# Regrouping the tokens of an attention kernel: eight in a row instead of eight sixteen apart

**Profile.** The page is one execution under the profiler, slowest core; times in us unless marked ns, Lnnn a source line. Parts: engine busy times, 40 slices in busy tenths (PEclk is TensorE's granted clock), DMA queues, the critical chain, the costliest instruction groups (busy, mean ns, idle before and its releaser), DMA issues.

```text
span 3014.5 us, 50598 instructions; the slowest of 8 cores (2996.9 to 3014.5 us)
## 1 busy us (share of the span) xinstructions
PE 2865.3 (95%) x16993; PEld 1609.1 (53%) x17106; DVE 1838.7 (61%) x3112; ACT 1028.4 (34%) x1885; POOL 158.0 (5%) x292
## 2 busy tenths in 40 slices
PE   5799999888999998989999899999999999999999
PEld 2465566555567665766676344444444444444444
DVE  2688788864565665656665555555555655555653
ACT  1565566453323322333233222222222222222221
POOL 0111111110000000000000000000000000000000
PEclk8999999999999999999999999999999999999999
DMA  9887777476656565766667622222222222222122
GB/s 223 157 176 174 169 176 173 120 158 196 231 184 199 190 194 176 215 182 204 200 220 209 178 64 63 52 48 60 64 64 53 53 56 60 64 63 53 46 53 53
DMA packets 504615, 397.31 MB, mean 132 GB/s; under 512 B 353572, under 2 KB 398756, under 8 KB 503080
## 3 DMA queue, kind: packets, MB, share of 16 engines
q1 hardware_dynamic: 494376, 368.90, 44.4%
q0 software_dynamic: 9984, 25.17, 5.7%
HBM read 280.70 MB, written 83.90 MB: 121 GB/s over the span
## 4 chain that ended last, share of the span: by engine, by line
PE 56%; DMA 20%; DVE 11%; issue 6%; SPq 6%; ACT 1%; DVEq 1%; POOL 0%; ACTq 0%; POOLq 0%
PE P L1023 15%; PE P L1002 15%; PE P L1009 15%; DMA prep<-uT 4%; DMA prep<-gT 4%; DMA prep<-dT 4%; PE P L883 3%; SPq L448 2%; DMA x2r<-scr_x 2%; PE P L837 2%; PE P L855 2%; DVE psums L1377 2%; DMA scr_x<-hb 1%; PE P L942 1%; DVE prep L1382 1%
## 5 line engine op out<-in xcount | busy, mean ns | idle before, releaser
L1002 PE MATMUL P<-Gw,xqT 128*128 128x512 fp8e4 x2048 | 485.5, 380 | 12.4 <-DMA xqT<-xq 11.2
L1009 PE MATMUL P<-Uw,xqT 128*128 128x512 fp8e4 x2048 | 484.0, 379 | 0.0
L1746 ACT ACTIVATE sg<-P,gs 128x512 f32<-128x512 f32 x256 | 175.9, 687 | 831.2 <-PE P L1002 756.3
L942 PE MATMUL P<-PJ,hid 128*128 128x512 bf16 x2000 | 447.5, 381 | 2.5
L1023 PE MATMUL P<-Dw,pT 128*128 128x512 fp8e4 x2048 | 447.1, 379 | 0.0
L1718 ACT ACTIVATE hid<-P,fcb_s 128x256 bf16<-128x256 f32 x512 | 214.9, 471 | 456.0 <-PE P L855 444.8
L1534 DVE TENSOR_TENSOR pbuf<-sg,P 128x512 f32<-128x512 f32 x256 | 175.1, 684 | 294.3 <-PE P L1009 291.1
L1002 PEld LDWEIGHTS P<-Gw,xqT 128*128 128x128 bf16 x2048 | 200.6, 98 | 255.6 <-issue 15.4
L1009 PEld LDWEIGHTS P<-Uw,xqT 128*128 128x128 bf16 x2048 | 200.5, 98 | 242.1 <-issue 0.8
L1023 PEld LDWEIGHTS P<-Dw,pT 128*128 128x128 bf16 x2048 | 200.4, 98 | 241.6
L942 PEld LDWEIGHTS P<-PJ,hid 128*128 128x128 bf16 x2048 | 200.0, 98 | 235.8 <-issue 6.1
(11 more groups left out here) (119 smaller groups left out, 3016.7 us busy)
## 6 DMA issues: line engine op xcount, KB each, us to landing
prep<-gT SPq DMA_DIRECT2D x128, 256.0 KB, 3.7
prep<-uT SPq DMA_DIRECT2D x128, 256.0 KB, 3.7
prep<-dT SPq DMA_DIRECT2D x128, 256.0 KB, 3.7
xr<-x SPq DMA_DIRECT2D x32, 512.0 KB, 5.3
scr_x<-hb SPq DMA_DIRECT2D x32, 512.0 KB, 4.0
x2r<-scr_x SPq DMA_DIRECT2D x32, 512.0 KB, 6.7
xp<-x SPq DMA_DIRECT2D x32, 512.0 KB, 7.1
scr_x<-xp SPq DMA_DIRECT2D x32, 512.0 KB, 4.2
```

Source lines behind the costliest of these rows:

```text
L942: mm = t.matmul(out=bank[:], lhsT=hid[:, (kc + 16) % 32, 128 * j:128 * (j + 1)], rhs=PJ[:, kc, 512 * n:512 * (n + 1)], start=(kc == first) ...
L1002: mm = t.matmul(out=GB[n % 2][:], lhsT=xqT[i % 2][:, kc, :], rhs=Gw[:, kc, 512 * n:512 * (n + 1)], start=(kc == 0), stop=(kc == KC - 1))
L1009: mm = t.matmul(out=UB[n % 2][:], lhsT=xqT[i % 2][:, kc, :], rhs=Uw[:, kc, 512 * n:512 * (n + 1)], start=(kc == 0), stop=(kc == KC - 1))
L1746: a.activation(out=sg[k % 2][:], in_=(P[0], P[1])[n % 2][:], func=AF.Silu, scale=gs[i % 2][:]).then_inc(f_sg, 1)
```

**Starting point.**

| | us |
|---|---|
| median of 3 runs | 3,023.57 (3,018.39 to 3,077.82) |
| the profiled execution's own time | 3,016.03 |
| its span on the slowest core | 3,014.5 |
| PE (TensorE) busy | 2,865.3 (95%) |
| DVE (VectorE) busy | 1,838.7 (61%) |
| ACT (ScalarE) busy | 1,028.4 (34%) |
| queue q1 (all of SyncE's transfers) | 494,376 packets, 368.90 MB, 44.4% of 16 engines |

**Computes.**

```python
q = jax.nn.elu(q) + 1.0                    # B, H=16, N, 64
k = jax.nn.elu(k) + 1.0
kv = jnp.einsum('bhnd,bhne->bnde', k, v)   # summed over the heads of a token
qkv = jnp.einsum('bhnd,bnde->bhne', q, kv)
k_sum = k.sum(axis=1)
qk = jnp.einsum('bhnd,bnd->bhn', q, k_sum)
attn = qkv / qk[..., None]
attn = attn.transpose(0, 2, 1, 3).reshape(B, N, C)
attn = attn @ o_w.T + o_b
```

**Modification.** A group of 8 tokens is now 8 neighbours (tokens 8g to 8g+7 of a half) instead of tokens g, g+16, g+32 and so on. A row of a group is (parity of the head, token, pair of heads) instead of (head, token). With that:

- `Kst` and `Qst` are kept token by token with the 8 feature blocks innermost, and `elu` writes pairs of elements at a stride of 8 elements;
- the splits write `Kd` and `Qd` group by group, in runs of 64 elements (128 bytes) instead of 128 elements;
- the score matmuls read 128 contiguous columns instead of every 16th;
- the quotient reads and writes 512 contiguous elements instead of runs of 4;
- the remap to `amid` has runs of 64 elements instead of 128, and the output projection reads its weights tile `amid` at a stride of 8 elements;
- v is stored in runs of 512 elements instead of 64, and loaded in runs of 64 instead of 1,024, by four transfers instead of two.

```diff
 def v_store(c, j):
-    s.dma_start(out=scr_v[c % 2][j].rearrange("h t e -> t h e"),
-                in_=Vst[j][:, :].rearrange("t (h e) -> t h e", h=H)
+    s.dma_start(out=scr_v[c % 2][j].rearrange("r t x -> t r x"),
+                in_=Vst[j][:, :].rearrange("t (r x) -> t r x", r=2)
                 ).then_inc(v_st[j], 16)
 def v_load(c):
-        s.dma_start(out=Vg[:, 16 * j:16 * j + 16, :], in_=scr_v[c % 2][j].rearrange(
-            "h (t g) e -> (h t) g e", t=8)).then_inc(vg_in, 16)
+        for r in range(2):
+            s.dma_start(out=Vg[64 * r:64 * r + 64, 16 * j:16 * j + 16, :],
+                        in_=scr_v[c % 2][j, r].rearrange(
+                            "(g t) (f e) -> g (t f) e", t=8, e=64).rearrange(
+                            "g x e -> x g e")).then_inc(vg_in, 16)
 def head_split(dst, st, done):
             s.dma_start(out=dst[64 * th:64 * th + 64, :].rearrange(
-                "d (f r t) -> d f r t", r=2, t=128)[:, :, par, :],
-                in_=st[64 * par:64 * par + 64, :, 128 * th:128 * th + 128]
-            ).then_inc(done, 16)
+                "d (g r x) -> d g r x", r=2, x=64)[:, :, par, :],
+                in_=st[64 * par:64 * par + 64, 128 * th:128 * th + 128, :].rearrange(
+                    "d (g t) f -> d g (t f)", t=8)).then_inc(done, 16)
 # remap of the quotients
-                out=amid[(c - 1) % 2][64 * par:64 * par + 64, :, 128 * th:128 * th + 128],
-                in_=amidB[64 * th:64 * th + 64, par::2, :]
+                out=amid[(c - 1) % 2][64 * par:64 * par + 64, 1024 * th:1024 * th + 1024
+                                      ].rearrange("d (g x) -> d g x", x=64),
+                in_=amidB[64 * th:64 * th + 64, :, par, :]
 # scores
-                      lhsT=Kd[64 * th:64 * th + 64, g::16],
-                      rhs=Qd[64 * th:64 * th + 64, g::16],
+                      lhsT=Kd[64 * th:64 * th + 64, 128 * g:128 * (g + 1)],
+                      rhs=Qd[64 * th:64 * th + 64, 128 * g:128 * (g + 1)],
 # output projection
-    mm = t.matmul(out=bank[:], lhsT=amid[c % 2][:, kc, 128 * j:128 * (j + 1)],
+    mm = t.matmul(out=bank[:], lhsT=amid[c % 2][:, 1024 * j + kc:1024 * (j + 1):8],
 # elu
-        out=st[:, kk:kk + 2, :].rearrange("p a t -> p (a t)"),
+        out=st[:, :, kk:kk + 2].rearrange("p t a -> p a t"),
 # quotient
-        out=amidB[:, :, :].rearrange("p h (t g) -> p (h t) g", g=16)[
-            :, :, 4 * st:4 * st + 4],
-        in0=NUM[:, :].rearrange("p (g k) -> p k g", g=4),
-        in1=rec[:, :].rearrange("p (g k) -> p k g", g=4),
-        op=ALU.mult).then_inc(at_num, 1)
+        out=amidB[:, 4 * st:4 * st + 4, :, :].rearrange("p g r x -> p (g r x)"),
+        in0=NUM[:], in1=rec[:], op=ALU.mult).then_inc(at_num, 1)
...
 # the mask, made on the host
-    p = np.arange(128)[:, None] % 8
-    q = np.arange(512)[None, :] % 8
+    p = np.arange(128)[:, None] // 8 % 8
+    q = np.arange(512)[None, :] // 8 % 8
```

More of the change, by code:

```diff
@@ L58, in build_nc @@
               dscr("scr_d8", [INNER, D], FP8)]
-    scr_v = [dscr("scr_v0", [2, H, 128, 64], BF16), dscr("scr_v1", [2, H, 128, 64], BF16)]
+    scr_v = [dscr("scr_v0", [2, 2, 128, 512], BF16), dscr("scr_v1", [2, 2, 128, 512], BF16)]
     scr_x2 = dscr("scr_x2", [ttot, D], F32)
@@ L82, in build_nc @@
     Vst = [at("Vst%d" % j, 64 + 2 * j, [128, D], BF16) for j in range(2)]
-    Kst = at("Kst", 68, [128, 8, CX], BF16)
-    Qst = at("Qst", 72, [128, 8, CX], BF16)
+    Kst = at("Kst", 68, [128, CX, 8], BF16)
+    Qst = at("Qst", 72, [128, CX, 8], BF16)
     Kd = at("Kd", 76, [128, H * 128], BF16)
@@ L104, in build_nc @@
     rec = at("rec", 158, [128, 512])
-    amidB = at("amidB", 164, [128, H, 128], BF16)
-    amid = [at("amid%d" % b, 168 - 8 * b, [128, KC, CX], BF16) for b in range(2)]
+    amidB = at("amidB", 164, [128, 16, 2, 64], BF16)
+    amid = [at("amid%d" % b, 168 - 8 * b, [128, CX * KC], BF16) for b in range(2)]
     gacc = [at("gacc%d" % i, 0, [128, D], extra=FB + 4096 * i) for i in range(2)]
@@ L432, in v_store @@
                 if c >= 2 and j == 0:
-                    s.wait_ge(vg_in, 32 * (c - 1))
-                s.dma_start(out=scr_v[c % 2][j].rearrange("h t e -> t h e"),
-                            in_=Vst[j][:, :].rearrange("t (h e) -> t h e", h=H)
+                    s.wait_ge(vg_in, 64 * (c - 1))
+                s.dma_start(out=scr_v[c % 2][j].rearrange("r t x -> t r x"),
+                            in_=Vst[j][:, :].rearrange("t (r x) -> t r x", r=2)
                             ).then_inc(v_st[j], 16)
@@ L515, in _ @@
                         for th in range(2):
-                            s.dma_start(out=amid[(c - 1) % 2][64 * par:64 * par + 64, :,
-                                                              128 * th:128 * th + 128],
-                                        in_=amidB[64 * th:64 * th + 64, par::2, :]
+                            s.dma_start(out=amid[(c - 1) % 2][64 * par:64 * par + 64,
+                                                              1024 * th:1024 * th + 1024
+                                                              ].rearrange("d (g x) -> d g x", x=64),
+                                        in_=amidB[64 * th:64 * th + 64, :, par, :]
                                         ).then_inc(am_in[(c - 1) % 2], 16)
@@ L815, in attn_ND @@
                 if st == 0:
-                    t.wait_ge(vg_in, 32 * (c + 1))
+                    t.wait_ge(vg_in, 64 * (c + 1))
                 if a > 0:
@@ L1160, in v_evac @@
                     v.wait_ge(v_st[j], 16 * c)
-                v.tensor_tensor(out=Vst[j][:, 512 * n:512 * (n + 1)],
-                                in0=XB[xidx[("v", c, i)] % 3][:],
-                                in1=vb[:, 512 * n:512 * (n + 1)], op=ALU.add).then_inc(v_out, 1)
+                v.tensor_tensor(out=Vst[j][:, :].rearrange("p (r f e) -> p f r e", r=2, e=64)[
+                                    :, 4 * n:4 * n + 4, :, :],
+                                in0=XB[xidx[("v", c, i)] % 3][:, :].rearrange(
+                                    "p (f r e) -> p f r e", r=2, e=64),
+                                in1=vb[:, 512 * n:512 * (n + 1)].rearrange(
+                                    "p (f r e) -> p f r e", r=2, e=64),
+                                op=ALU.add).then_inc(v_out, 1)
             def elu(c, k):
@@ L1174, in elu @@
                 v.scalar_tensor_tensor(
-                    out=st[:, kk:kk + 2, :].rearrange("p a t -> p (a t)"),
-                    in0=Eb[U % 2][:], scalar=1.0, in1=Rb[U % 2][:],
+                    out=st[:, :, kk:kk + 2].rearrange("p t a -> p a t"),
+                    in0=Eb[U % 2][:, :].rearrange("p (a t) -> p a t", a=2), scalar=1.0,
+                    in1=Rb[U % 2][:, :].rearrange("p (a t) -> p a t", a=2),
                     op0=ALU.min, op1=ALU.add).then_inc(kq_out, 1)
```

**Forecast.** It took TensorE to bound each attention chunk, with a second loop close behind. Contiguous scores were to gain 36 us and added packets and later transfers to give back 24, leaving 12: 3,011 us, between 2,976 and 3,052.

**Outcome.** Run time went up by 3.0%.

| | before, us | after, us |
|---|---|---|
| median | 3,021.86 (4 runs) | 3,114.06 (4 runs, 3,111.97 to 3,214.22) |
| the profiled execution's own time | 3,016.03 | 3,115.63 |
| its span on the slowest core | 3,014.5 | 3,114.1 |
| DVE busy in the span | 1,838.7 | 2,021.4 |

The change made the kernel 1.030 times as long (95% interval 1.027 to 1.032). The prediction was 3,011 us, 2,976 to 3,052.

A forecast was written before the change was run, and what follows sets the result against it.

The forecast's parts named there:

- what comes: Attention transfers: about 6,400 more packets a chunk on top of 11,760, giving back two thirds of the gain, 24 of 36 us.
- DMA then stands near 0.9: Attention chunks: small packets at 15 to 20 ns add 5 to 7 us of all 16 engines, raising DMA from 0.75.
- So TensorE bounds a chunk: Attention chunks of 256 tokens: TensorE, busy 36.67 of 38.00 us, sets the chunk's length, with a second loop close behind.
- 36 us from the scores: Attention score matmuls: contiguous operands save 0.6 us a step, 2.4 us a chunk, 36 us in 15 TensorE-bound chunks.
- close behind: Attention's second loop: quotients on VectorE, remaps through SyncE's queue, store of x2, then VectorE's centering, which waits for it.
- The quotient: VectorE in attention: falls from 0.94 us to the mask product's 0.68 us, about 1.2 us of VectorE a chunk.
- The way to the other side: Attention: DMA engines saturate, v and x2 store come late, chunks grow 2 us: 3,050 us; slower by over 2% had 0.15.

**Why the prediction was wrong.**

The main cause of the slowdown: `elu` on VectorE. The change lets it write its bf16 results one element into each 16 bytes, and that operation, on 128x512 elements, went from 689 to 2,451 ns. It runs 8 times in a chunk, 14 us of VectorE, where VectorE had only 6 us free; the chunk grew from 38.0 to 44.4 us, and over 15 chunks that is 96 us against 92 measured. Shown from both sides: with this write alone made contiguous again the changed kernel took 0.998 times the time before; with this write alone made strided the kernel before took 1.030 times, as much as the whole change. With the layout of the change kept and neighbouring pairs written instead of single elements, `elu` took 688 ns and the kernel 1.000 times the time before.

**The step that failed: "what comes".** The prediction set a gain of 36 us on TensorE against 24 us given back, and what was given back was the added packets and the transfers that they delay, nothing else; the write of `elu` stood in it at nothing, without a reason, and cost 14 us of VectorE a chunk. It named the stride that TensorE loses and never the one that VectorE gains, although the change takes a stride of 32 bytes from the read of the scores and puts one of 16 bytes into the write of `elu`. The profile before held a warning: eight strided score matmuls took 1.10 us where eight contiguous ones of the same columns took 0.41, and the quotient with runs of 4 elements took 0.94 us in the chain where a contiguous product took 0.68. Both say that strided access costs here, and neither was carried over to `elu`.

**"DMA then stands near 0.9": mis-sized.** The prediction gave each added packet 15 to 20 ns and so the 16 engines 5 to 7 us more in a chunk. (Its own factors, 6,400 packets at that price over 16 engines, give 6 to 8 us, and no row shows the rate at which it took the large packets out.) The packets did come, 36,424 in two chunks instead of 23,520, but the time of all of them only went from 694 to 724 us of one engine, under 1 us more of all 16 in a chunk. In the packets' own records of those two chunks one of 256 bytes took 20.7 ns on average before, and one of 128 bytes 12.3 ns after. And v's store, now in runs of 1,024 bytes, took 50 us instead of 106. The prediction added packets at a fixed price and left out that the old ones became cheaper with their bytes. With `elu` contiguous and the same packets in a chunk of 37.6 us, the DMA share stood at 0.75, as before. The Trainium skill, "DMA: Bandwidth & Descriptors", section "Why small descriptors are slow (HBM only)", states that transfers from SBUF to SBUF don't suffer the penalty of small descriptors. The trace agrees in the main: the same bytes took 1.2 times as long in packets of 128 bytes as in packets of 256, though v's loads, from DRAM, are among those of 128. Whether the packets cost the kernel anything at all is not shown: the changed kernel with `elu` contiguous took 0.998 times the time before (0.996 to 1.000), the kernel before with the contiguous scores alone 0.9956 (0.9935 to 0.9978), and these intervals overlap.

**"So TensorE bounds a chunk", 36 us from the scores: mechanism right, term too large.** The prediction took 0.6 us off each of four steps of score matmuls in a chunk, 36 us over 15 chunks. A score matmul fell from 420 to 228 ns, and TensorE's busy time in a chunk by about 2 us (36.0 to 33.9 us on average over seven chunks, with the scores alone contiguous). Yet that kernel gained 0.44% (0.22 to 0.65), 13 us. The prediction had seen the second loop "close behind", over the quotients, their remaps to `amid`, the store of the x2 rows and VectorE's centering of later rows, which waits for that store, and still took the whole 36 us as a gain before it let the packets give some back. Where two loops are nearly as long, speeding one up gives at most their difference, and 13 us are 0.9 us a chunk. What exactly holds the chunk at 37.5 us once `elu` is mended stays open: with neighbouring pairs written, putting the store of x2 ahead of the remaps took VectorE's wait for it from 17.0 to 2.8 us in seven chunks of one core, and the time stayed at 1.001 times that before; TensorE's waits for the remaps and for the load of v rose by 14.2 us in those chunks.

**The quotient: right.** The prediction had it fall from 0.94 to 0.68 us and gave that 1.2 us of VectorE a chunk (four times 0.26 us are 1.0). It fell from 1,034 to 683 ns in the changed kernel with `elu` contiguous, 1.4 us a chunk; in the change itself it took 735 ns.

**Where it would have been right by luck.** With `elu` contiguous the changed kernel took 0.998 times the time before, about 6 us less, well inside the range. But what kept the rest of the 36 us was not the 5 to 7 us of DMA time a chunk that the prediction gave back for the packets: their measured time grew by under 1 us, and the contiguous scores alone, without any new packet, already lost 23 of the 36.

**The way to the other side: right direction, wrong cause.** The prediction's strongest way to a slowdown was 3,050 us through saturated DMA engines. The time was 3,114 us, and the DMA share fell from 0.75 to 0.63.

**What to carry to other kernels.**

When a layout changes, list every operand that touches the tile, with its innermost step before and after, for each engine, and price the ones that become strided as carefully as those that become contiguous: here one stride was taken out of the scores' read and another came into `elu`'s write. If one must stay, order the loop so that neighbouring elements are written together: here pairs at a stride of 16 bytes cost 688 ns and single elements 2,451. And before crediting a gain to the busiest engine, look for the loop of waits that is nearly as long; it sets the most that can be had.

**What the runs showed of the hardware.**

- VectorE, bf16 results, 128x512: 689 ns contiguous, 688 ns in pairs at a stride of 16 bytes, 2,451 ns in single elements at that stride. ScalarE paid far less for its smaller stride: `Eb`, bf16 in single elements at a stride of 4 bytes, took 548 ns a 128x256 block, against 474 ns contiguous.
- TensorE's weight load from `amid` at a stride of 16 bytes took 144 ns instead of 98, and that was hidden: the matmuls of 512 columns behind it stayed at 379 ns.
- A DMA packet of half the bytes took 0.6 of the time: 12.3 ns for 128 bytes in the changed kernel, 20.7 ns for 256 bytes in the kernel before, on average over two chunks.
- The granted clock in the attention was lower in the changed kernel: 0.96 in each of the six stretches of 45 us from 280 to 550 us, where before it was 1.00 in six of seven stretches of 38 or 39 us and 0.96 in one. In the chunk shown TensorE stood idle for 2.29 us ahead of the output projection; in the stretch after that it was granted 0.68 of full speed (0.5 of it is the level of 1.2 GHz, 1.0 that of 2.4 GHz), and eight matmuls of v took 3.00 us, against 1.89 us later in the chunk:

```profile
431.90:437.20 5.30, 5.30 (x18) 2.40 (x19) 5.08 (x4) 0.00 (x0) 0.00 (x0) 0.68 0.56 112
```

```profile
431.87 2.54 PE L841 MATMUL P<-Wo,amid 128*128 128x512 bf16 x8 [2.29 <-DMA amid<-amidB]
434.21 3.00 PE L898 MATMUL P<-Wv,xnT 128*128 128x512 bf16 x8
...
449.30 1.89 PE L898 MATMUL P<-Wv,xnT 128*128 128x512 bf16 x8 [0.29 <-DVE hb L1219]
```

The next chunk shows the same (idle 2.35 us, then 0.72 from 476 to 482 us); the chunks on either side of these two do not (idle 1.82 us, then 1.00 from 387 to 393 and from 520 to 526 us). VectorE was busy 5.08 of the 5.30 us shown, so the slower clock probably hid behind the cause above; no run separates the two. In the changed kernel with `elu` contiguous the clock was 1.00 in all seven stretches of 38 us from 280 to 546 us.
